# First and last four steps anew: bias products summed on GpSimd, all queries and keys emptied by ScalarE, last scores moved

### What does this kernel compute?

```python
def mha(q_in, k_in, v_in, wq, bq, wk, bk, wv, bv, wo, bo, padding_mask, causal):   # layers 0 and 1
    q, k, v = heads(q_in @ wq + bq), heads(k_in @ wk + bk), heads(v_in @ wv + bv)
    scores = einsum('bhqd,bhkd->bhqk', q, k)              # masked (causal in layer 0)
    attn = nan_to_num(softmax(scores / sqrt(64)))
    return einsum('bhqk,bhkd->bhqd', attn, v) @ wo + bo

x  = layer_norm(mha(x, x, x, sa..., causal=True) + x)     # layer 0
x  = layer_norm(mha(x, ctx, ctx, ca..., causal=False) + x)  # layer 1
x  = layer_norm(relu(x @ ffn_w1 + ffn_b1) @ ffn_w2 + ffn_b2 + x)
q, k, v = rope(heads(x @ Wq)) / 8, rope(heads(ctx @ Wk)), heads(ctx @ Wv)          # layer 2
y  = x + einsum('bhqk,bhkd->bqhd', softmax(masked(q k^T)), v) @ Wo
y  = (y - mean(y)) * rsqrt(var(y) + 0.001) * ln_gamma + ln_beta
```

### What does the change do?

1. Sixteen matmuls per kernel (eight per layer) made bvwo. Now GpSimd multiplies wo by the bias (128x1024) and folds the product in three additions, and TensorE sums over partitions with one matmul per layer, at the end of step 1 instead of ahead of its P. bvwo is copied at the end of ScalarE's step 1.
2. Of the four banks of queries or keys of layers 0 and 1 VectorE emptied the last. Now ScalarE empties all four (in step -1 they alternate; step -2 is as it was).
3. In step -1 the value weights are split behind the banks of keys, and the first validity counts move beside the exponentials of step 0. In step 15 GpSimd, not ScalarE and VectorE, splits the value weights of layer 1.
4. In steps 46 and 47 the scores of unit 47 are moved ahead of P of step 46, values go ahead of heads, ScalarE empties all P banks, and Y of step 46, with its statistics, is emptied in step 47 behind the shifts.
5. In the steps of layer 2 the centring by the FFN's mean (fgain), and fout where no FFN chunk is in the step, stand ahead of the maxima.

The diff, with bookkeeping left out at "...":

```diff
--- before.py
+++ after.py
@@ -88,7 +88,7 @@
 def turned_by(u):
-    return "AA" if by_head(u) or u == N - 2 else "DA" if u > N - 2 else "DD"
+    return "AA" if by_head(u) or u >= N - 2 else "DD"
 def rest_by_scalar(u):
@@ -108,7 +108,7 @@
 def fills(u):
-    heads = [("O", b, "D" if u == END - 1 and b else "A") for b in range(2)] if heads_in_ring(u) else []
+    heads = [("O", b, "D" if u >= N and b else "A") for b in range(2)] if heads_in_ring(u) else []
     turn_in = [("T", 0, "AD")] if u % 2 == 0 and projected(u) is not None and not by_head(u) else []
@@ -118,7 +118,7 @@
         for j in range(4):
-            project.append((name + "r", j, "D") if rotary(u) else (name, j, "AAAD"[j]))
+            project.append((name + "r", j, "D") if rotary(u) else (name, j, ("AAAD" if u == FIRST else "ADAD" if u < 0 else "AAAA")[j]))
     next_in = [("T", 0, "AD")] if u % 2 and by_head(u + 1) else []
@@ -128,6 +128,9 @@
             + result + next_in
+    if u == N - 2:
+
+        return deferred + values + heads + probabilities + result
     if u % 2:
...
@@ -204,11 +208,17 @@
 ROTATED = Tally(lambda u: [(n, j, v) for n, j, _ in fills(u) if n[1:] == "r" for v in rotations(n, j)])
+def stat_step(u):
+
+    return N - 1 if u == N - 2 else u
+
+
 def vector_order(u):
     if not attends(u):
-        return (emptied[:1] + [("weights", 0), ("weights", 1)] + emptied[1:]) if u < 0 else emptied
+        weights = [("weights", 0), ("weights", 1)]
+        return emptied[:1] + weights + emptied[1:] if u == FIRST else emptied + weights[1:] if u < 0 else emptied
     before = [("norm", j, u - 1) for j in range(1 if rest_by_scalar(u - 1) else 2)] if by_head(u - 1) else []
@@ -223,17 +233,22 @@
     if by_head(u):
-        return maxima + those("FT") + those("Qr", "Kr") + before + fgain + [("sum", 0)] + more_weights + fout + those("Y") + ffn \
-            + those("T") + stat
+        late, fout = (fout, []) if ffn else ([], fout)
+        return fout + fgain + maxima + those("FT") + those("Qr", "Kr") + before + [("sum", 0)] + more_weights + late + those("Y") \
+            + ffn + those("T") + stat
+    if u == N - 2:
+        return maxima + [("shift", 0), ("shift", 1)] + before + [("sum", 0)]
+    if u == N - 1:
+        late = [("empty", len(fills(N - 2)) - 1, N - 2)]
+        return maxima + [("shift", 0), ("shift", 1)] + late + [("norm", 0, u - 1), ("norm", 1, u - 1), ("sum", 0),
+                                                               ("norm", 0, u), ("norm", 1, u)] + those("Y")
     head = maxima + before + those("FT") + ([] if u % 2 else those("T")) + [("shift", 0), ("shift", 1)] + those("P")
     if by_head(u + 1):
-        return head + [("sum", 0), ("norm", 0, u)] + weights + those("K") + [("norm", 1, u)] + fout + more_weights + ffn \
-            + those("Y", "T") + stat
+        return head + [("sum", 0), ("norm", 0, u)] + weights + [("norm", 1, u)] + fout + more_weights + ffn + those("Y", "T") + stat
     if u % 2:
-        return head + more_weights + [("sum", 0), ("norm", 0, u)] + those("K") + [("norm", 1, u)] + weights + fout + ffn \
-            + stat + fgain + those("Y")
-    return head + [("sum", 0), ("norm", 0, u), ("norm", 1, u)] + weights + those("Y", "Q")
+        return head + [("sum", 0), ("norm", 0, u), ("norm", 1, u)] + weights + fout + ffn + stat + fgain + those("Y")
+    return head + [("sum", 0), ("norm", 0, u), ("norm", 1, u)] + weights + those("Y")
 VSTEP = Tally(vector_steps)
@@ -242,8 +257,8 @@
     emptied = [(at, n, j) for at, (n, j, who) in enumerate(fills(u)) if "A" in who]
-    ahead = [e for e in emptied if e[1] in ("PP", "O", "FT") or e[1] == "T" and u % 2 == 0
-             or e[1] == "V" and (e[2] == 0 or u != N - 1)]
+    first = ("PP",) if attends(u) and u >= N - 2 else ("PP", "O", "FT", "V")
+    ahead = [e for e in emptied if e[1] in first or e[1] == "T" and u % 2 == 0]
     return ahead, [e for e in emptied if e not in ahead]
...
@@ -400,9 +417,9 @@
             if u < 0:
-                return {(-2, False): (0, 0), (-2, True): (0, 1), (-1, False): (0, 2)}.get((u, after_input))
-
-            return {(UNITS - 3, False): (1, 0), (UNITS - 2, False): (1, 1), (UNITS - 1, True): (1, 2),
+                return {(-2, False): (0, 0), (-2, True): (0, 1), (-1, True): (0, 2)}.get((u, after_input))
+
+            return {(UNITS - 3, False): (1, 0), (UNITS - 2, False): (1, 1),
                     (2 * UNITS - 3, False): (2, 0), (2 * UNITS - 3, True): (2, 1), (2 * UNITS - 1, True): (2, 2)}\
@@ -419,6 +436,10 @@
             return a, b[:, ::-1, :]
+
+        def products(layer):
+
+            return turn[:, layer, :, :].rearrange("d a (p e) -> d (a p) e", e=E)
         def ring(u, at):
...
@@ -680,13 +701,10 @@
             def bias_of_values():
-                pe.wait_ge(first_loaded, 16)
-                pe.wait_ge(wo_loaded, 32)
                 for layer in range(2):
-                    for p in range(PAIRS):
-                        last = mm(ps_a[:, 2 + layer, 0:E], bv[:, layer, p:p + 1].broadcast_to([128, 128]), wo[:, layer, p, :],
-                                  start=(p == 0), stop=(p == PAIRS - 1))
-                    last.then_inc(bvwo_done, 1)
+                    pe.wait_ge(multiplied, MULTIPLIED * (layer + 1))
+                    mm(ps_a[:, 2 + layer, 0:E], valid[:, 2, 0:1].broadcast_to([128, 128]), products(layer)[:, 0, :],
+                       start=True, stop=True).then_inc(bvwo_done, 1)
             def keep_clock(n):
@@ -698,22 +716,23 @@
                     pe.wait_ge(setup_dve, MASKED if u else FIRST_MASKED)
-                if attends(u):
+                if attends(u) and u != N - 1:
                     scores(u)
                 for at, (name, j, _) in enumerate(fills(u)):
-                    if (u, name, j) == (1, "P", 0):
-
-                        bias_of_values()
+                    if (u, name, j) == (N - 2, "P", 0):
+                        scores(N - 1)
                     if (name, j) == ("O", 0):
                         keep_clock(4)
+                if u == 1:
+                    bias_of_values()
         @block.scalar
@@ -729,6 +748,9 @@
                 elif name == "V":
+                    if u == N - 2:
+
+                        act.wait_ge(filled, FILL.at(u, "O", 1))
                     ins = nc.scalar.activation(vv[:, u % 2, j, :, :].rearrange("k p d -> k (p d)"), bank[:, :], ACT.Copy)
@@ -834,21 +856,19 @@
                         act.wait_ge(first_loaded, 16)
-                    if (name, j, u) == ("V", 1, UNITS - 1):
-                        split_high(u, after_input=True)
                 if attends(u):
                     heads_out(u)
+                for at, name, j in behind:
+                    empty(u, at, name, j)
+                    if (name, j) == ("K", 3) or (name, j, u) == ("K", 2, -1):
+                        split_high(u, after_input=True)
                 if u == 1:
                         nc.scalar.activation(bvwo[:, layer, :], ps_a[:, 2 + layer, 0:E], ACT.Copy).then_inc(bvwo_read, 1)
-                for at, name, j in behind:
-                    empty(u, at, name, j)
-                    if (name, j, u) == ("K", 2, 2 * UNITS - 3):
-                        split_high(u, after_input=True)
         @block.vector
...
@@ -971,6 +991,8 @@
                     dve.wait_ge(filled, FILL.at(u, "PP", 1))
+                if j == 0 and u == N - 1:
+                    dve.wait_ge(filled, FILL.at(u - 1, "P", 1))
                 dve.wait_ge(dve_step, VSTEP.at(u, "max", 0 if split_heads(u) else j))
@@ -1041,7 +1063,9 @@
             def beside_exponentials(u):
-                if u == 2:
+                if u == 0:
+                    keys_at_all(0, slice(0, READY), FIRST_MASKED, FIRST_VALID)
+                elif u == 2:
                     masks(slice(READY, UNITS))
@@ -1064,8 +1088,6 @@
                     before_m1()
-                if u == 0:
-                    keys_at_all(0, slice(0, READY), FIRST_MASKED, FIRST_VALID)
                 for name, j, *unit in vector_order(u):
...
@@ -1130,6 +1152,26 @@
                 G.tensor_tensor(res[:, :], zn[:, :], X[:, unit, :], ALU.add).then_inc(pool_step, 1)
+
+            def bias_products():
+
+                pool.wait_ge(first_loaded, 16)
+                pool.wait_ge(wo_loaded, 32)
+                for layer in range(2):
+                    t, done = products(layer), MULTIPLIED * layer
+                    G.tensor_tensor(t, wo[:, layer, :, :], bv[:, layer, :, None].broadcast_to([128, PAIRS, E]), ALU.mult)\
+                     .then_inc(multiplied, 1)
+                    for k, n in enumerate((4, 2, 1)):
+                        pool.wait_ge(multiplied, done + k + 1)
+                        G.tensor_tensor(t[:, 0:n, :], t[:, 0:n, :], t[:, n:2 * n, :], ALU.add).then_inc(multiplied, 1)
+
+            def split_values():
+
+                pool.wait_ge(filled, FILL.at(UNITS - 1, "V", 1))
+                pool.wait_ge(w_loaded[2], 32)
```

(28 more changed lines are left out.)

### Where does the old version spend its time?

One profiled execution on the slowest core, in us unless ns is written; L12 is line 12 of the kernel. 1 busy time (PEld: TensorE's weight loads), 2 busy tenths in 40 slices (PEclk: granted clock), 3 DMA queues, 4 the chain that ended last, 5 costly groups with the idle time before them and its releaser, 6 DMA issues.

```text
span 533.2 us, 23834 instructions
## 1 busy us (share of the span) xinstructions
PE 509.9 (96%) x10364; PEld 473.3 (89%) x10364; DVE 459.3 (86%) x836; ACT 344.6 (65%) x944; POOL 279.0 (52%) x571
## 2 busy tenths in 40 slices
PE   7889999999999999999999999999999999999985
PEld 6889988899998999999999998888989899998875
DVE  4789999998899888978888899999889898898854
ACT  6556465475674674756456585777677887887751
POOL 1112442443533534533436346887686887887814
PEclk9899999999999999999999999999999999999989
DMA  8910000000012010000000000000000000000000
GB/s 237 334 40 3 4 1 2 4 1 2 4 42 82 2 42 2 2 3 4 1 2 2 3 2 3 3 2 3 4 7 7 14 9 9 14 8 9 9 13 17
DMA packets 10839, 12.75 MB, mean 24 GB/s; under 512 B 752, under 2 KB 8432, under 8 KB 10736
## 3 DMA queue, kind: packets, MB, share of 16 engines
q1 hardware_dynamic: 10736, 11.24, 7.1%
HBM read 10.18 MB, written 1.05 MB: 21 GB/s over the span
## 4 chain that ended last, share of the span: by engine, by line
PE 67%; DVE 19%; POOL 6%; issue 3%; ACT 2%; DMA 1%; SPq 0%; POOLq 0%; DVEq 0%
PE ps_p L656 12%; PE ps_p L486 7%; PE ps_p L487 6%; PE ps_p L488 6%; PE ps_p L627 6%; PE ps_a L541 5%; PE ps_a L563 4%; PE ps_p L616 3%; PE ps_a L523 3%; PE ps_p L618 3%; PE ps_p L617 3%; DVE total L988 3%; PE ps_p L563 3%; DVE turn L887 3%; DVE probsT L893 2%
## 5 line engine op out<-in xcount | busy, mean ns | idle before, releaser
L1137 POOL TENSOR_TENSOR small<-mv,epsilon 128x1 f32<-128x1 f32 x48 | 9.1, 190 | 183.7 <-DVE mv L916 183.7
L656 PE MATMUL ps_p<-wo,headsT 128*128 128x128 f32 x768 | 94.6, 276 | 2.7 <-DVE headsT L895 0.9
L656 PEld LDWEIGHTS ps_p<-wo,headsT 128*128 128x128 f32 x768 | 90.3, 192 | 6.2 <-issue 1.6
L887 DVE TENSOR_TENSOR turn<-ps_p,rope 128x1024 f32<-128x1024 f32 x64 | 76.2, 1221 | 13.3 <-PE ps_p L488 9.5
L732 ACT ACTIVATE vv<-ps_p 128x512 f32<-128x512 f32 x96 | 57.0, 617 | 42.2 <-PE ps_p L618 39.0
L988 DVE TENSOR_REDUCE total<-probs 128x16 f32<-128x1024 f32 x48 | 58.1, 1211 | 4.5 <-ACT probs L775 2.6
L768 ACT ACTIVATE probs<-ps_a,top 128x64 f32<-128x64 f32 x256 | 55.9, 354 | 5.7 <-DVE top L960 4.6
L486 PE MATMUL ps_p<-xT_hi,wq_hi 128*128 128x256 f32 x192 | 58.6, 305 | 0.5 <-DVE wq_lo L1014 0.5
L488 PE MATMUL ps_p<-xT_hi,wq_lo 128*128 128x256 f32 x192 | 54.1, 282 | 0.3 <-issue 0.3
L487 PE MATMUL ps_p<-xT_lo,wq_hi 128*128 128x256 f32 x192 | 54.2, 282 | 0.0
L728 ACT ACTIVATE xT_hi<-ps_p 128x256 fp32r<-128x256 f32 x24 | 9.2, 384 | 65.8 <-PE ps_p L606 33.8
(11 more groups left out here) (139 smaller groups left out, 1433.2 us busy)
## 6 DMA issues: line engine op xcount, KB each, us to landing
out<-y_out SPq DMA_DIRECT2D x16, 64.0 KB, 2.1
X<-in_x SPq DMA_DIRECT2D x1, 768.0 KB, 7.7
across<-in_across SPq DMA_DIRECT2D x1, 704.0 KB, 10.3
wq_raw<-in_L_xattn_sa_wq SPq DMA_DIRECT2D x2, 256.0 KB, 3.4
wk_raw<-in_L_xattn_sa_wk SPq DMA_DIRECT2D x1, 512.0 KB, 4.9
wv_raw<-in_L_xattn_sa_wv SPq DMA_DIRECT2D x1, 512.0 KB, 7.8
wo<-in_L_xattn_sa_wo SPq DMA_DIRECT2D x1, 512.0 KB, 8.6
wo<-in_L_xattn_ca_wo SPq DMA_DIRECT2D x1, 512.0 KB, 9.7
```

The costliest lines, as they stand in the source:

```text
L656: last = mm(bank[:, 0:E], headsT[:, p, :, :].rearrange("r b q -> r (b q)"), wo[:, layer % 2, p, :], start=(p == 0), stop=(p == PAIRS - 1))
L887: ins = V.tensor_tensor(turn[:, j % 2, :, :].rearrange("d a (h b t) -> d a h b t", h=2, t=S), bank[:, None, :].broadcast_to([128, 2, 512]) ...
```

### How fast was the old version?

| | before |
|---|---|
| time, median of 3 runs | 532.74 us (532.27 to 533.69) |
| time of the profiled execution | 535.0 us |
| its span in the profile | 533.2 us |
| TensorE (PE) busy | 509.9 us, 96% |
| VectorE (DVE) busy | 459.3 us, 86% |
| ScalarE (ACT) busy | 344.6 us, 65% |
| GpSimd (POOL) busy | 279.0 us, 52% |
| chain that ended last | PE 67%, DVE 19%, POOL 6% |
| mean granted TensorE clock | 0.991 |

### Faster or slower?

Change in run time: -1.6%.

| | before | after |
|---|---|---|
| time, median | 533.22 us (4 runs, 532.27 to 533.93) | 524.80 us (4 runs, 522.81 to 527.22) |
| ratio | | 0.9839, 95% interval 0.9810 to 0.9868 |
| span of the profiled execution | 533.2 us | 525.3 us |
| TensorE (PE) busy | 509.9 us | 506.3 us |
| VectorE (DVE) busy | 459.3 us | 436.8 us |

The kernel is 8.4 us faster. TensorE's busy time fell by only 3.6 us, so more than half of the gain is TensorE's idle time. VectorE's share of the chain of waits fell from 19% to 4%.

What follows compares the result with a forecast made beforehand. TensorE was taken to bound the kernel almost everywhere, leaving its work, idle time near both ends and small waits to win; 1.3 + 0.5 + 2.3 + 2.7 + 3.7 = 10.5 us, from 532.7 to 522.2 us, range 518.0 to 527.5.

Steps and rivals of the forecast that it cites:

- The start of step 0: Scores of step 0: with the value weights' split behind the keys and keys shared evenly, they start about 1.3 us earlier.
- 0.5 us for the clock: Stretch behind the start of step 0: the granted clock, 0.82 there, may fall less, counted at 0.5 us.
- The bias products: Steps 1 and 2: 3.2 us leave TensorE, GpSimd makes the products by near 29 us, VectorE's chain then limits; 2.3 us won.
- Layers 0 and 1: VectorE sheds one emptying of two tiles per step to ScalarE, taking away waits like 0.57 us at 53.28; 2.7 us won.
- strongest rival: ScalarE finishes keys over 1 us later, TensorE waits at 15 step pairs: 15 us lost, about 540 us; chance of slower 0.03.
- The end: Steps 46 and 47: last unit's scores ahead of transposes, 1.65 us wait at 513.97 and part of slow clock go; 3.7 us.

### Why was the prediction right in direction and range, and where its steps failed?

**The main cause.** The kernel went from 533.2 to 524.8 us, and the largest part of it comes from relieving VectorE: with VectorE emptying the fourth bank of queries and keys again, and all the rest of the change kept, it took 530.8 us, 6.0 us more. Up to 1.7 us of these are a stretch of low clock that this kernel had behind a wait of TensorE of 2.10 us ahead of step 2. The relief pays so much only together with the other parts. Put alone into the kernel before, it gave 0.9 us (531.9 against 532.8 us), and together with the bias products 2.8 us (529.6 against 532.4 us).

The time between the starts of the scores of steps 0, 2, 16, 30 and 46 in the profiles says where the difference between 6.0 and 0.9 us lies. Inside the changed kernel the relief is worth 1.9 us from step 0 to 2 and 5.4 us from 2 to 16 (low clock included), and nothing from 30 to 46; alone it won 0.9 and 2.3 us there and lost 1.3 us from 30 to 46. In both cases it lost 0.6 us from 16 to 30. Of the difference from 2 to 16, 1.6 us are the wait ahead of step 16: with GpSimd splitting the value weights and VectorE emptying the keys it was 2.02 us, against 0.46 us before; up to 1.7 us are the low clock. Why the stretch from 30 to 46 gets longer with the relief alone, no run shows.

**The start of step 0, counted at 1.3 us and 0.5 us for the clock: mis-sized.** The prediction had the keys emptied earlier, with the split of the value weights behind them. The wait ahead of the first scores did fall from 2.07 to 1.06 us, but in two kernels with the old order of the start it was 1.06 and 1.24 us too, so its fall alone shows nothing. When step 0 starts hangs first on the transfer of the key weights, for which ScalarE's split of them waits (timelines, before and after):

```profile
7.15 1.06 ACT L806 ACTIVATE wk_hi<-wk_raw 128x1024 fp32r<-128x1024 f32 x1 [1.05 <-DMA wk_raw<-in_L_xattn_sa_wk]
```

```profile
8.09 1.06 ACT L828 ACTIVATE wk_hi<-wk_raw 128x1024 fp32r<-128x1024 f32 x1 [2.65 <-DMA wk_raw<-in_L_xattn_sa_wk]
```

Counted from that split, the scores of step 0 came 7.64 us later in the kernel before, and 6.80, 7.69 and 7.81 us later in three others with the old order; with the new order it was 6.62 to 7.00 us in four kernels whose clock stayed up. So the order is worth 0.6 to 1.2 us against three of the four, and nothing against one. In the changed kernel itself it was 8.02 us: TensorE had waited 1.94 us for the key weights (0.62 us before), and the clock stood at half speed from 11.8 to 15.2 us. With the later transfer, step 0 started at 16.11 instead of 14.79 us. The slow stretch of the clock moved; that it goes away was not shown.

**The bias products, counted at 2.3 us: right in size, wrong in what it needs.** From the scores of step 0 to those of step 2 the profile fell from 19.04 us (at least 17.3 with the low clock's cost of up to 1.7 us off) to 15.48 us, some 2 us. With either half taken back out of the changed kernel, and no low clock there, it was 17.4 and 17.5 us. The step treated the products as one term and the relief of VectorE as another. They are one term. With the products moved to GpSimd alone the kernel took 534.0 us against 532.8 us, since TensorE then waited 1.75 us for VectorE's keys, and GpSimd's products held up two of VectorE's normalisations (3.16 instead of 1.29 us); with ScalarE's emptying alone that stretch took 18.10 us, since TensorE's 32 passes were still there; with both it took 15.34 us. TensorE's matmuls and VectorE's chain were two paths of nearly equal length, and one shortened path leaves the other to set the time. The estimate of GpSimd's products, 10.6 us done near 29 us, met 10.2 us done at 29.94 us.

**Layers 0 and 1, counted at 2.7 us: met, by another sum.** Steps 2 to 16 took 3.3 us less and steps 16 to 30 took 0.6 us more. ScalarE's emptying alone gives 2.3 us of the first. The rest comes in step 15 (9.59 us against 10.53 with ScalarE's emptying alone), where the split of the value weights has left VectorE for GpSimd. That part has no run of its own. The loss is the mechanism that the prediction had as its strongest rival, that ScalarE empties the keys over 1 us later than VectorE did and TensorE waits for them in each pair of steps. It came at a quarter of that size and in fewer steps: ahead of steps 4 to 20 TensorE now waits 0.18 to 0.20 us for ScalarE's keys in every second step, where ahead of steps 10, 12, 14, 18 and 20 it had waited for none, and the step ahead of each of these five takes 0.25 to 0.28 us longer.

**The end, counted at 3.7 us: wrong step.** It said that the wait of 1.65 us at 513.97 goes, because VectorE no longer stands between steps 46 and 47. That wait was never VectorE's. It stood in the middle of 64 matmuls of one group, released by nothing, and the profile called it "issue". The changed kernel has it again, 1.56 us at 502.40 in the middle of 128 matmuls, with the low clock behind it. In both the short matmuls of the scores and of the weighted values, 200 in all, follow each other at once. With the scores behind eight transposes the pause was gone and the end took 28.6 us, against 30.8 with the pause and the low clock. That the instruction stream runs dry there is argued, not shown. The new order by itself gave 0.6 to 1.3 us.

**What the prediction left out.** The new place of the centring in layer 2, which it did not price, is worth 1.1 to 2.0 us of steps 30 to 46: with it put back alone the kernel took 526.3 us, and that stretch 178.1 instead of 176.2 us (up to 177.0 us in the other kernels with the new place). A pair of centring operations takes 0.78 to 1.13 us ahead of the maxima and took 1.62 us with the old place put back, beside GpSimd's rotary sums. They stood in a chain that VectorE and GpSimd led: in the kernel before, the chain of waits from 326 to 420 us gives VectorE's rotary products 14.3% and GpSimd's sums 19.6%:

```profile
by line: DVE turn L887 14.3%; POOL qT L1118 10.4%; POOL kT L1118 9.2%; DVE fz L939 7.7%; issue 6.8%; DVE total L988 4.9%; PE ps_p L677 3.8%; PE ps_p L656 3.8%; PE ps_a L523 3.1%; PE ps_p L486 2.9%; POOL zn L1148 2.5%; DVE probs L1003 2.4%; 
```

In the changed kernel TensorE leads this stretch:

```profile
by line: PE ps_p L677 15.5%; PE ps_p L507 10.2%; PE ps_a L544 10.1%; PE ps_p L648 8.0%; PE ps_p L509 7.8%; PE ps_p L508 7.5%; PE ps_p L584 7.0%; PE ps_p L698 5.7%; DVE turn L907 5.6%; issue 3.4%; PE ps_p L637 3.0%; PE ps_p L638 3.0%; PE ps_
```

**The sum.** Predicted 10.5 us, measured 8.4. Up to step 2 it had 4.1 us where the profile shows 2.2, and at the end 3.7 us where it shows 1.3; 1.6 us from layer 2 were missing. The profiled executions differ by 7.9 us in all. That the sum came within 2.1 us owes something to luck, as two terms were too large and one was not there.

### What carries over to other kernels?

Where two engines' chains are nearly equal, a part that shortens one of them can show little by itself, and its worth depends on what else is in the kernel: 0.9 us put in alone, 6.0 us taken out of the whole. Test such parts both ways, and compare the time between two fixed events of the program, which told 2 us apart where medians of four runs did not. Before a wait is counted as won, look at what released it: one that stands inside a group of matmuls and is called "issue" belongs to no engine that a new order relieves.

### What did the runs show of the hardware?

**VectorE held up for a whole GpSimd operation.** An operation of 128x16 took 2.33 instead of 0.23 us beside a GpSimd subtraction of 2.35 us, and one centring operation of 128x128 took between 0.33 and 1.36 us in the kernel before. In the changed kernel the split of the value weights on GpSimd did the same to a pair of normalisations, 1.29 us elsewhere (timeline):

```profile
163.46 3.45 DVE L1025 TENSOR_TENSOR probs<-probs,rinv 128x512 f32<-128x512 f32 x2
163.47 2.90 POOL L1174 TENSOR_TENSOR wv_lo<-wv_raw,wv_hi 128x1024 fp32r<-128x1024 f32 x1
```

It costs nothing there, since ScalarE empties the keys and the scores wait 0.18 us. The Trainium skill, "SBUF — State Buffer", section "SBUF: two separate sides", says of the port pair that VectorE and GpSimd share that it "is an **exclusive lock**, not a bandwidth split"; the equal lengths of 2.33 and 2.35 us agree with it.

**A pause inside a long run of short matmuls.** In nine of the ten kernels profiled TensorE paused 1.1 to 1.8 us, with nothing named, once in a run of 200 short matmuls (64 for weighted values next to 136 for scores), and in the tenth, where eight transposes stand between them, it did not. Shorter runs are not free of it: eight of the ten had pauses of 0.5 to 1.9 us with nothing named between 331 and 372 us too, one of them, of 1.91 us, inside 128 matmuls of scores.

**The low clock follows some waits, not all.** The granted clock fell to half, 1.2 GHz, for 3.4 us after waits of TensorE of 1.83 to 2.25 us in the first 34 us of five kernels, after pauses of 1.65, 1.56 and 1.48 us near the end, and after one of 1.91 us at 348 us. It did not fall after pauses of 1.81, 1.54 and 1.49 us near the end of three others, nor after waits of 2.02 us ahead of step 16 and of 1.75 us ahead of step 2 in two kernels. So the length of the wait alone does not decide it in these traces.
